# Two heads in the two halves of the partitions, and a causal mask added by a matmul

**Profile.** One profiled execution on the slowest core, in us unless ns is written; L12 is line 12 of the kernel. 1 busy time (PEld: TensorE's weight loads), 2 busy tenths in 40 slices (PEclk: granted clock), 3 DMA queues, 4 the chain that ended last, 5 costly groups with the idle time before them and its releaser, 6 DMA issues. The chain is left out here.

```text
span 1458.0 us, 26355 instructions
## 1 busy us (share of the span) xinstructions
PE 1281.5 (88%) x7410; PEld 693.9 (48%) x7410; DVE 1213.2 (83%) x3765; ACT 879.8 (60%) x1244; POOL 530.1 (36%) x658
## 2 busy tenths in 40 slices
PE   2989999999999867899999999829999999999965
PEld 0223333333333245677877777513544444545453
DVE  4768997889888888799999999947888678778767
ACT  1256665666666774688888887603655445555642
POOL 0321321313300565355655556623434134230135
PEclk9999999999999987999999999957999789889977
DMA  7633222133130001011111111141111101110001
GB/s 190 152 92 78 50 51 61 39 65 71 40 67 1 2 1 38 31 50 44 49 45 43 50 44 44 43 86 56 47 33 47 42 25 50 46 35 23 2 15 43
DMA packets 44150, 72.47 MB, mean 50 GB/s; under 512 B 9252, under 2 KB 27556, under 8 KB 43684
## 3 DMA queue, kind: packets, MB, share of 16 engines
q1 hardware_dynamic: 44040, 71.15, 18.7%
HBM read 58.14 MB, written 12.45 MB: 48 GB/s over the span
## 5 line engine op out<-in xcount | busy, mean ns | idle before, releaser
L514 ACT ACTIVATE arena<-PB 128x1024 f32<-128x1024 f32 (+3 forms) x512 | 441.4, 864 | 324.5 <-PE PB L430 172.9
L446 PE MATMUL PA<-ops 96*128 96x512 bf16 (+3 forms) x1024 | 374.0, 369 | 62.6 <-DMA ops<-scratch_q 24.3
L602 DVE TENSOR_REDUCE MX<-PA 128x1 f32<-128x512 f32 x512 | 337.9, 682 | 76.1 <-PE PA L446 70.0
L597 DVE CUSTOM_DVE_ANT_0 W<-PA,W 128x256 f32<-128x256 f32 (+3 forms) x512 | 244.0, 484 | 85.4 <-issue 78.6
L425 PE MATMUL PB<-ops 98*128 98x512 bf16 (+3 forms) x1024 | 294.0, 354 | 6.1 <-DMA ops<-MT 4.4
L446 PEld LDWEIGHTS PA<-ops 96*128 96x128 bf16 x1024 | 102.1, 100 | 370.0 <-DVE MX L602 176.3
L410 PE MATMUL PV<-arena,VO 128*32 128x512 f32 (+3 forms) x2048 | 240.7, 543 | 5.5 <-ACT arena L514 5.5
L1057 DVE TENSOR_TENSOR HL<-arena,HH 128x512 fp32r<-128x512 f32 x256 | 231.5, 936 | 1.2 <-ACT HH L1261 1.2
L1257 ACT ACTIVATE arena<-PB,W 128x512 f32<-128x512 f32 x256 | 177.2, 692 | 74.7 <-DVE HL L1057 47.1
L1261 ACT ACTIVATE HH<-PB,W 128x512 fp32r<-128x512 f32 x256 | 177.1, 692 | 0.0
L540 POOL TENSOR_TENSOR MS<-zero,MX 128x16 bf16<-128x16 f32 x64 | 13.7, 215 | 425.1 <-DVE MX L602 260.8
(11 more groups left out here) (161 smaller groups left out, 1788.3 us busy)
## 6 DMA issues: line engine op xcount, KB each, us to landing
G<-gates SPq DMA_DIRECT2D x64, 256.0 KB, 3.2
ops<-scratch_k SPq DMA_DIRECT2D x96, 96.0 KB
ops<-scratch_q SPq DMA_DIRECT2D x128, 64.0 KB
scratch_q<-SPL SPq DMA_DIRECT2D x48, 128.0 KB, 2.3
ops<-scratch_q SPq DMA_DIRECT2D x64, 96.0 KB
ops<-scratch_q SPq DMA_DIRECT2D x128, 32.0 KB
W<-w_dram SPq DMA_DIRECT2D x2, 2048.0 KB, 12.9
ops<-fill_dram SPq DMA_DIRECT2D x4, 768.0 KB
```

What stands on the lines that cost most here:

```text
L446: m = pe.matmul(PA[j % 2][:, 0:keys(i)], QO[0:MAX_ROW, bi % 2, h, i * 128:(i + 1) * 128], KO[0:MAX_ROW, bi % 2, h // share, 0:keys(i)], st ...
L514: nc.scalar.activation(P[:, u % 4, 2 * half:2 * half + 2, q0(t):T], PB[half][:, :].rearrange("p (j s) -> p j s", j=2)[:, :, q0(t):T], ACT. ...
L597: ins = nc.vector.tensor_tensor_reduce(out=MASKED[:, j % 2, 0:keys(i)], in0=PA[j % 2][:, 0:keys(i)], in1=mask_w[:, T - keys(i):T], scale=1 ...
L602: ins = nc.vector.tensor_reduce(mx, PA[j % 2][:, 0:keys(i)], AX.X, ALU.max)
```

**Old kernel.**

| | us |
|---|---|
| time, median of 3 runs (lowest to highest) | 1453.64 (1448.17 to 1456.77) |
| span of the profiled execution | 1458.0 |
| PE busy, whole span | 1281.5 (88%) |
| DVE busy, whole span | 1213.2 (83%) |
| ACT busy, whole span | 879.8 (60%) |
| stretch 75 to 500 us (first attention), 425 us: PE, DVE, ACT busy | 408.02, 366.19, 282.23 |
| stretch 970 to 1330 us (second attention), 360 us: PE, DVE, ACT busy | 330.27, 273.29, 178.08 |
| granted PE clock in these two stretches, share of full | 0.98, 0.87 |
| DVE maxima of the first attention (L602), 512 of them | 337.9, mean 0.682 each; idle before them 76.1, of which 70.0 waiting for PE's PA |
| DVE mask and maximum of the second (L597), 512 | 244.0; idle before them 85.4 |
| mask matmuls of `score_t` (L430), 512 | 106.7, mean 0.228 each |

**Task.**

```python
x = x + _layernorm(_L0_attn_ref(_layernorm(x), ...))   # 16 heads of 8, no mask
x = x + _layernorm(_L0_ffn_ref(_layernorm(x), ...))    # 8 experts, top 2
x = x + _layernorm(_L1_attn_ref(_layernorm(x), ...))   # rope, 16 query heads, 4 key heads, causal mask
x = x + _layernorm(_L1_ffn_ref(_layernorm(x), ...))    # channel mix with the previous token

# both attentions, per batch and head:
dot = jnp.einsum('bthd,bshd->bhts', q, kk)             # second one: / sqrt(8) + mask
att = jax.nn.softmax(dot, axis=-1)
out = jnp.einsum('bhts,bshd->bthd', att, v)
```

**Modification.** The operands of a head take 48 rows in place of 96: six of the nine products of the parts are kept. Even heads lie in partitions 0 to 49, odd heads in 64 to 113 (48 rows of products and two of the maximum), so that a `score` or `score_t` uses one half of the array's rows. The `score_t` of the two heads of a half are now issued apart, in an order where a `score` of one half of the rows is followed by a `score_t` of the other. In the second attention `score` is followed by a matmul of identity and mask over 128 columns into the same bank, and DVE takes a plain maximum, as in the first attention. A `score_t` half gets its two mask matmuls after its last product. A group's operands are loaded by 12 DMAs in place of 8, its maxima by 4 in place of 2, and the fill of the zero rows goes.

```diff
 SPLITS = 3
-TERM_ROWS = SPLITS * SPLITS * HD
-MAX_ROW = 96
+TERMS = [SPLITS - s for s in range(SPLITS)]
+TERM_ROWS = sum(TERMS) * HD
 MAX_PARTS = 2
-ROWS = MAX_ROW + MAX_PARTS
+ROWS = TERM_ROWS + MAX_PARTS
+TILE_ROWS = 64
+PAIRS = NH // 2
...
-        QO = ops[:, 0:2 * NH * T].rearrange("p (c h t) -> p c h t", c=2, h=NH)
-        KO = ops[:, 2 * NH * T:].rearrange("p (c h t) -> p c h t", c=2, h=NH)
+        QO = ops[:, 0:2 * NH * T].rearrange("p (c h t) -> p c h t", c=2, h=NH)[:, :, 0:PAIRS]
+        KO = ops[:, 2 * NH * T:].rearrange("p (c h t) -> p c h t", c=2, h=NH)[:, :, 0:PAIRS]
         P = arena[:, :].rearrange("p (r h t) -> p r h t", r=4, h=HG)
...
 
+        def rows_of(r, first, n):
+
+            return slice(r * TILE_ROWS + first, r * TILE_ROWS + first + n)
+
         def fill_operands(sp):
 
-            for k, o in enumerate((QO, KO)):
-                sp.dma_start(o[TERM_ROWS:MAX_ROW].rearrange("p c h t -> p (c h t)").bitcast(F32),
-                             fill[0:MAX_ROW - TERM_ROWS, :]).then_inc(filled, 16)
-            sp.dma_start(KO[MAX_ROW:MAX_ROW + MAX_PARTS].rearrange("p c h t -> p (c h t)").bitcast(F32),
-                         fill[MAX_ROW - TERM_ROWS:, :]).then_inc(filled, 16)
-        FILLED, CLEARED = 48, 2
+            for r in range(2):
+                sp.dma_start(KO[rows_of(r, TERM_ROWS, MAX_PARTS)].rearrange("p c h t -> p c (h t)").bitcast(F32),
+                             fill.rearrange("p (c n) -> p c n", c=2)).then_inc(filled, 16)
+        FILLED, CLEARED = 32, 2
...
-            QK_DMAS = 8
+            QK_DMAS, M_DMAS = 4 * SPLITS, 2 * MAX_PARTS
+            keys_at = (lambda h: h // share) if share > 1 else (lambda h: h // 2)
...
 
-                def score_t(b, bi, u, half):
+                def score_t(b, bi, u, half, j):
 
                     g, t = divmod(u, NT)
                     n = b * UNITS * 2 + u * 2 + half
-                    if half == 0 and t == 0:
-                        pe.wait_ge(m_loaded[g], (b + 1) * 16 * MAX_PARTS)
-                    if not (isinstance(b, int) and b == 0 and u == 0):
+                    h = g * HG + half * 2 + j
+                    if half == 0 and j == 1 and t == 0:
+                        pe.wait_ge(m_loaded[g], (b + 1) * 16 * M_DMAS)
+                    if j == 1 and not (isinstance(b, int) and b == 0 and u == 0):
                         pe.wait_ge(S["p_ready"], n - 1)
-                    for j in range(2):
-                        h = g * HG + half * 2 + j
-                        kv = h // share
-                        m = pe.matmul(PB[half][:, j * 512 + q0(t):j * 512 + T],
-                                      KO[0:ROWS, bi % 2, kv, t * 128:(t + 1) * 128], QO[0:ROWS, bi % 2, h, q0(t):T],
-                                      start=True, stop=not causal)
-                        if causal:
-                            at = j * 512 + q0(t)
+                    r = rows_of(h % 2, 0, ROWS)
+                    m = pe.matmul(PB[half][:, j * 512 + q0(t):j * 512 + T],
+                                  KO[r, bi % 2, keys_at(h), t * 128:(t + 1) * 128], QO[r, bi % 2, h // 2, q0(t):T],
+                                  start=True, stop=not causal)
+                    if causal and j == 0:
+                        for k in range(2):
+                            at = k * 512 + q0(t)
                             m = pe.matmul(PB[half][:, at:at + 128], mask_b[:, :], ident_b[:, :],
                                           start=False, stop=True)
-                    m.then_inc(S["b_full"], 1)
+                    if j == 0:
+                        m.then_inc(S["b_full"], 1)
 
                 def score(b, bi, u, j):
 
@@ -443,30 +446,31 @@
                         pe.wait_ge(qk_loaded[g], (b + 1) * 16 * QK_DMAS)
                     if not (isinstance(b, int) and b == 0 and u == 0 and j < 2):
                         pe.wait_ge(S["a_free"], n - 1)
-                    m = pe.matmul(PA[j % 2][:, 0:keys(i)], QO[0:MAX_ROW, bi % 2, h, i * 128:(i + 1) * 128],
-                                  KO[0:MAX_ROW, bi % 2, h // share, 0:keys(i)], start=True, stop=True)
+                    r = rows_of(h % 2, 0, TERM_ROWS)
+                    m = pe.matmul(PA[j % 2][:, 0:keys(i)], QO[r, bi % 2, h // 2, i * 128:(i + 1) * 128],
+                                  KO[r, bi % 2, keys_at(h), 0:keys(i)], start=True, stop=not causal)
+                    if causal:
+                        m = pe.matmul(PA[j % 2][:, keys(i) - 128:keys(i)], ident_b[:, :], mask_b[:, :],
+                                      start=False, stop=True)
                     m.then_inc(S["a_full"], 1)
...
                 def unit(b, bi, u):
                     st = stages(bi)
                     ahead = score_unit(b, bi, u)
 
-                    if ahead:
-                        score(*ahead, 0)
-                    if "attend" in st:
-                        score_t(b, bi, u, 0)
-                    if ahead:
-                        score(*ahead, 1)
-                    if "attend" in st and u > 0:
-                        values(b, bi, u - 1)
-                    if "finish" in st and u == 0:
-                        values(b - 1, bi - 1, UNITS - 1)
-                    if ahead:
-                        score(*ahead, 2)
-                    if "attend" in st:
-                        score_t(b, bi, u, 1)
-                    if ahead:
-                        score(*ahead, 3)
+                    for half in range(2):
+                        if ahead:
+                            score(*ahead, 2 * half)
+                        if "attend" in st:
+                            score_t(b, bi, u, half, 1)
+                        if ahead:
+                            score(*ahead, 2 * half + 1)
+                        if "attend" in st:
+                            score_t(b, bi, u, half, 0)
+                        if half == 0 and "attend" in st and u > 0:
+                            values(b, bi, u - 1)
+                        if half == 0 and "finish" in st and u == 0:
+                            values(b - 1, bi - 1, UNITS - 1)
                     if u in MISC and MISC[u][1] in st:
...
                     g, t = divmod(u, NT)
                     i = NT - 1 - t
                     v.wait_ge(S["a_full"], b * UNITS * NT + u * NT + j + 1)
-                    mx = MX[:, bi % 2, g, i, j:j + 1]
-                    if causal:
-                        nc.vector.memset(carry[:, j % 2:j % 2 + 1], 0.0)
-                        ins = nc.vector.tensor_tensor_reduce(
-                            out=MASKED[:, j % 2, 0:keys(i)], in0=PA[j % 2][:, 0:keys(i)],
-                            in1=mask_w[:, T - keys(i):T], scale=1.0, scalar=-3e38, op0=ALU.add, op1=ALU.max,
-                            accum_out=mx)
-                    else:
-                        ins = nc.vector.tensor_reduce(mx, PA[j % 2][:, 0:keys(i)], AX.X, ALU.max)
-                    ins.then_inc(S["a_free"], 1)
+                    at = j % 2 * 2 + j // 2
+                    mx = MX[:, bi % 2, g, i, at:at + 1]
+                    nc.vector.tensor_reduce(mx, PA[j % 2][:, 0:keys(i)], AX.X, ALU.max).then_inc(S["a_free"], 1)
...
-                        dst = scratch["k" if k else "q"][bi % 2, s * HD:(s + 1) * HD, 0:heads * T]
+                        at = SPLITS - 1 - s if k else s
...
-                    kc = slice(g * kg * T, (g + 1) * kg * T)
-                    qc = slice(g * HG * T, (g + 1) * HG * T)
-                    kd = KO[:, bi % 2].rearrange("p h t -> p (h t)")
-                    qd = QO[:, bi % 2].rearrange("p h t -> p (h t)")
-                    for s in range(SPLITS):
-                        sp.dma_start(kd[n * s:n * (s + 1), kc], sk[:, kc]).then_inc(qk_loaded[g], 16)
-                        cut = s * HD
-                        sp.dma_start(qd[n * s:n * (s + 1) - cut, qc], sq[cut:n, qc]).then_inc(qk_loaded[g], 16)
-                        if s:
-                            sp.dma_start(qd[n * (s + 1) - cut:n * (s + 1), qc],
-                                         sq[0:cut, qc]).then_inc(qk_loaded[g], 16)
+                    if share == 1:
+                        skh = sk.rearrange("d (h r t) -> r d h t", r=2, t=T)
+                    sqh = sq.rearrange("d (h r t) -> r d h t", r=2, t=T)
+                    two = slice(g * HG // 2, (g + 1) * HG // 2)
+                    for r in range(2):
+                        at = 0
+                        for s, terms in enumerate(TERMS):
+                            dst = rows_of(r, at, terms * HD)
+                            at += terms * HD
+                            if share == 1:
+                                sp.dma_start(KO[dst, bi % 2, two, :], skh[r, s * HD:n, two, :]
+                                             ).then_inc(qk_loaded[g], 16)
+                            else:
+                                sp.dma_start(KO[dst, bi % 2, g, :], sk[s * HD:n, g * T:(g + 1) * T]
```

(28 more changed lines are left out.)

**Predicted.** Both attentions were taken as close to PE's issue limit (busy 96% and 92%), the first paced by a DVE-PE ring. Terms 13 - 25 + 26 + 92, about 106 us, were shaded to 86: 1540 us, range 1435 to 1640.

**Outcome.** The edit cost 26.1% of the run time.

The changed kernel takes 1831.03 us (median of 4 runs, 1826.29 to 1838.87) against 1453.83 us before: a ratio of 1.2606, with a 95% interval of 1.2554 to 1.2658. It is 377 us slower.

What follows compares the result with a forecast made beforehand.

Steps and rivals of the forecast that it cites:

- the largest term: Second attention, PE: half-array products alternating with full-array masks, some 12 more shape changes a unit, 0.06 us each, plus 92 us.
- the ring: First attention, DVE and PE: two maxima, second score, values, third score set the pace; an added 0.1 us loses some 13 us.
- What DVE dropped: Second attention: memset and accumulator read gone at each maximum, 0.56 us a unit, only 0.2 counted as path, minus 25 us.
- The strongest way to the other side: Shape changes free, paired heads overlap in first attention, DVE's saving comes through in second: about 1425 us; chance of faster 0.2.
- 51 us from the pairs: First attention, in the faster case: paired heads overlap, so PE saves 0.1 us at each of four pairs a unit.
- 26 for the masks: Second attention, PE: four more mask matmuls a unit at 0.05 us from start to start, plus 26 us.

**Why the prediction was wrong.**

The direction was right and the size far off: 1540 us were predicted, in a range of 1435 to 1640, and 1831.03 us measured.

- **The main cause.** In the second attention the change alternates matmuls on 64 rows of the array (score, score_t) with mask matmuls on all 128. With six such changes of shape in a half unit (two heads), TensorE's granted clock was 0.50, 1.2 GHz in place of 2.4, through the whole stage: it went from 417.8 to 819.6 us, PE busy without a gap. With the mask matmuls cut to 64 rows, in the same count and order (half of the mask left out), the kernel took 1441.1 us; with all matmuls of the change regrouped to four changes of shape, 1453.49 us (ratio to before 1.0013, 0.9972 to 1.0053).
- **The step that failed**: the largest term, "some 12 more changes a unit" at 0.06 us, 92 us. It priced each change as a stall at an unchanged clock, and the low clock was not in the sum at all. The stall is 0.11 us, about the 0.1 us that the prediction had as its upper value: at the high clock a 128-column product is followed after 0.16 us across a change and after 0.05 us without one. The Trainium skill, page "TensorEngine Tiling (Array Packing)", section "Key Properties", says that changing the tiling mode drains TensorE. With that the trace agrees: 0.11 us a change, at either level of the clock. When 512-column full-array matmuls without other use were put behind the masks, with the changes left as they were, the clock was 0.97 and the kernel fell to 1673.82 us, with more work. Taking out the price of that filler, at most some 135 of the 402 us lost in this stage are stalls, mask matmuls and products that no longer run side by side, at the high clock, and some 267 us or more the clock (an estimate from the starts in that one trace, whose first 90 us of the stage still ran at the low clock). By the first part alone the time would have been near 1561 us (1673.82 - 113, the filler's price), within the range.
- **The clock is pulled down, not merely left low.** When the first two batches ran without the score mask, the clock stood at 1.00; the mask matmuls began at 1026.9 us, and from 1030 to 1040 us it was 0.52, then 0.50.
- **The first attention** was predicted to lose 13 us: a score_t was put into a ring that was taken to set the pace (two maxima, a score, values, the next score), at 0.1 us a unit. It gained 12.6 us: score and score_t in different halves of the rows start 0.01 us apart, so values follows 0.32 us after the score, as before (0.31 us), and the 0.1 us did not arise. That the ring sets the pace was not shown: the same order on all rows, where nothing runs side by side, made the kernel 0.44% slower (0.03 to 0.84%), some 6 us where 13 to 26 had been expected of the ring, and cutting values in two, to shorten the ring, made it 0.9% slower in place of faster.
- **What DVE dropped** (memset and accumulator read, 0.14 us a maximum) was counted as 25 us of gain and brought none on half rows: without any mask on the scores the kernel took 1443.32 us, with it on DVE 1440.59. In the changed kernel DVE waited some 1 us for PE before each 512-column maximum. A gain was missed elsewhere: the second attention's first operands were waited for 10 us less. Before, the fill of the zero rows, two DMAs of 768 KB, stood ahead of them; with the halves in the first attention alone, which needs no such fill and loads the second one's operands on all rows, in as many bytes as before, the wait was 4.13 us in place of 16.25.
- **The strongest way to the other side**, that the changes of shape are free while products side by side and the lighter DVE maxima gain, at about 1425 us, was not met: up to four changes in a half unit cost nothing that can be seen, but the two kernels with four took 1443.09 and 1453.49 us, and one with all masks at the end of the half unit, two changes, 1489.81; why that order is slower was not tried. Its sum does not come out either: 51 us from the pairs (0.1 us, four a unit, 128 units) and 26 from DVE, against 26 for the masks, lead to about 1402 us.

What stays open: by what measure six changes bring the clock down and four don't. The number alone is not it, since with six and the filler the clock rose to its high level some 60 us after the fillers had begun, and stayed near it; doubling the half-array products instead left it at 0.50 (2101.93 us).

**What to carry to other kernels.**

Keep neighbouring matmuls in one shape of the array, or group them so that the shape changes seldom: count the changes in an inner loop before adding a small matmul of another shape. Read the granted clock by stage, not only PE's busy share: here PE showed 100% busy at half the clock. Halving the rows pays where two products really start together; in this kernel it did in the first attention, and with the second attention left on all rows, its mask added by a matmul, the kernel took 1420.72 us, 2.3% less than before (0.9725 to 0.9816). About 12 us of that come from the zero rows that need no filling any more: look at what stands in the DMA queue ahead of a stage's first operands.

**What the runs showed of the hardware that was not expected.**

- More work made the kernel faster: 512 extra full-array matmuls took it from 1831.03 to 1673.82 us, with the granted clock at 0.97 in place of 0.50.
- Full-array products with half-array masks, the mirror image, ran at 0.50 as well: 1926.95 us. A matmul of 64 columns that adds zeros, put between two masks so that there were eight changes of shape in a half unit, took the kernel from 1453.49 to 1801.15 us.
- At the low clock the change of shape costs about the same in time as at the high one: a 256-column product was followed after 0.32 us, 0.11 us more than the 0.21 us that 256 columns take at 1.2 GHz (half of the 0.43 us from start to start of 512-column matmuls at a clock of 0.50). At the high clock it was 0.16 us against 0.05 for 128 columns, 0.11 us as well.
